# A state-space scan that runs in PSUM, with its products on another engine, for the first of four pairs

**Profiler page.** The page is one execution under the profiler, slowest core; times in us unless marked ns, Lnnn a source line. Parts: engine busy times, 40 slices in busy tenths (PEclk is TensorE's granted clock), DMA queues, the critical chain, the costliest instruction groups (busy, mean ns, idle before and its releaser), DMA issues. The chain is left out here.

```text
span 2639.4 us, 31277 instructions
## 1 busy us (share of the span) xinstructions
PE 2184.3 (83%) x11024; PEld 1329.6 (50%) x11024; DVE 1635.3 (62%) x2717; ACT 1029.5 (39%) x1611; POOL 288.8 (11%) x332
## 2 busy tenths in 40 slices
PE   6999999999999988755568887888797879849994
PEld 4666666666666655532223344434443444636663
DVE  5555555555555566546999899979998983220002
ACT  1222222222222222114765776576658742212220
POOL 1111111111111111100100000000000000310005
PEclk8999999999999999877788887979798886559997
DMA  6000100010000000010111111011001101103333
GB/s 218 1 0 17 41 8 0 17 40 9 0 17 25 23 1 0 1 40 33 38 48 39 38 48 38 18 39 48 32 17 54 48 27 60 43 19 100 100 100 111
DMA packets 57469, 102.55 MB, mean 39 GB/s; under 512 B 7828, under 2 KB 39087, under 8 KB 56832
## 3 DMA queue, kind: packets, MB, share of 16 engines
q1 hardware_dynamic: 54272, 93.67, 10.7%
q0 software_dynamic: 3072, 7.28, 0.9%
HBM read 87.10 MB, written 14.94 MB: 39 GB/s over the span
## 5 line engine op out<-in xcount | busy, mean ns | idle before, releaser
L1772 PE MATMUL pa<-arena 128*128 128x512 f32 x512 | 315.5, 747 | 111.9 <-DVE arena L1347 111.9
L1339 DVE TENSOR_TENSOR_SCAN arena<-arena 128x1024 f32<-128x1024 f32 x128 | 292.2, 2283 | 12.3 <-ACT arena L809 12.0
L1550 PE MATMUL pa<-arena 128*128 128x512 f32 x512 | 228.8, 600 | 12.4 <-DVE arena L1011 11.7
L1772 PEld LDWEIGHTS pa<-arena 128*128 128x128 f32 x512 | 106.2, 227 | 248.8 <-DVE arena L1347 146.6
L1560 PE MATMUL po<-arena 128*128 128x256 f32 x1024 | 230.1, 381 | 0.0
L672 ACT COPY arena<-po 128x512 f32<-128x512 f32 x64 | 37.5, 586 | 463.0 <-PE po L1515 463.0
L525 POOL TENSOR_SCALAR arena<-arena 128x2 f32<-128x2 f32 (+1 forms) x92 | 27.5, 299 | 1648.3 <-DVE arena L1206 934.1
L1560 PEld LDWEIGHTS po<-arena 128*128 128x128 f32 x1024 | 191.2, 189 | 31.9 <-issue 3.5
L793 ACT ACTIVATE arena<-arena 128x510 f32<-128x510 f32 x256 | 170.2, 715 | 60.8 <-DVE arena L1339 54.2
L1481 PE MATMUL pt<-arena 128*128 128x128 f32 x756 | 119.8, 289 | 81.9 <-DMA arena<-rows_to_experts 19.9
L1036 DVE TENSOR_TENSOR arena<-pa,arena 128x512 f32<-128x512 f32 x256 | 158.2, 680 | 26.1 <-PE pa L1495 25.3
(11 more groups left out here) (254 smaller groups left out, 3687.2 us busy)
## 6 DMA issues: line engine op xcount, KB each, us to landing
arena<-bc_rows SPq DMA_DIRECT2D x64, 512.0 KB, 4.3
arena<-in_L_ffn_W SPq DMA_DIRECT2D x16, 1024.0 KB, 7.5
arena<-in_L_attn_W SPq DMA_DIRECT2D x8, 1024.0 KB, 5.3
rows_to_experts<-arena SPq DMA_DIRECT2D x4, 1024.0 KB, 12.4
arena<-rows_to_experts SPq DMA_DIRECT2D x8, 512.0 KB, 8.6
rows_from_experts<-arena SPq DMA_DIRECT2D x8, 512.0 KB, 3.3
arena<-in_x SPq DMA_DIRECT2D x4, 512.0 KB, 7.7
arena<-in_rows SPq DMA_DIRECT2D x8, 256.0 KB, 3.2
```

What stands on the lines that cost most here:

```text
L1339: v.tensor_tensor_scan(h.rearrange(flat), decay.rearrange(flat), h.rearrange(flat), 0.0, ALU.mult, ALU.add).then_inc(scan_done, 1)
L1550: last = mm(pa[(i + 2) % 4][:, :], w1[:, k, ts(i, P)], yT[:, k, :], start=k == 0, stop=k == KC - 1)
L1772: last = mm(pa[c][:, :], ident, uh[i % len(uh)][:, n, :], start=g == 0 and n == 0, stop=g == NS // NG - 1 and n == NG - 1)
```

**Starting point.**

| | us |
|---|---|
| time, median of 3 runs | 2653.42 |
| the profiled execution | 2641.24 |
| its span | 2639.4 |
| TensorE matmul busy in it | 2184.3 (83%) |
| VectorE | 1635.3 (62%) |
| ScalarE | 1029.5 (39%) |
| GpSimd | 288.8 (11%) |
| first pair's units, from VectorE's first product with B to the end of its last product with C | 1252.23 to 1421.68 |

**Task.**

```python
# per pair of sequences: 512 channels x 16 states x 2 x 256 tokens
decay = exp(dt * A)                  # then rounded down to multiples of 2**-15
u     = dt * x * B                   # B, C: one row per state, the same for all channels
h[t]  = decay[t] * h[t - 1] + u[t]   # h = 0 ahead of each sequence
y     = sum over states of h * C
```

**Patch.** It acts on the units of the first pair only. ScalarE's last step writes the decays of one state (128 x 512) into one of three PSUM banks instead of back into `dA`; the decay of 0 at the start of a sequence comes from a fixed value in the step buffer. VectorE's scan takes one bank at a time, with its result in the same bank, and its product with C reads the bank and writes the sum's operand to memory. The product with B is GpSimd's, and GpSimd's deviations for the head work stand between these products.

```diff
+STATISTICS = (0, 8, 21)
+def alone(p, q, n):
+    return p is not None and n is not None and q is None
...
+    state_banks = (pt[1], po[0], po[1])
...                                                       GpSimd
-            if n is not None:
+            if alone(p, q, n):
+                pool.wait_ge(bc_kept, 16)
+                pool.wait_ge(dtx_ready, 2)
+                for one in steps16:
+                    nc.gpsimd.memset(one.rearrange("p n (s t) -> p (n s) t", s=2)[:, :, 0], DECAY_STEPS - 1.0).then_inc(tops_ready, 1)
+                for i in range(UNITS):
+                    g, c = i // IC, i % IC
+                    if c == 0:
+                        pool.wait_ge(rows_in[g % 2], 32 * (g // 2 + 1))
+                    if i >= len(uh):
+                        pool.wait_ge(ysum_done, i - len(uh) + 1)
+                    nc.gpsimd.tensor_tensor(uh[i % len(uh)], dtx[:, c, :].unsqueeze(1).broadcast_to([P, NG, W]), Bs[g % 2], ALU.mult)\
+                        .then_inc(u_ready, 1)
+                    if i - 1 in STATISTICS:
+                        deviations(GROUPS + groups + STATISTICS.index(i - 1) + 1, 0, TT)
+            elif n is not None:
...                                                       ScalarE
-                if i >= len(dA):
+                if i >= len(dA) and not (crossless and p == 0):
                     act.wait_ge(scan_done, UNITS * p + i - len(dA) + 1)
...
+            def decay_banks(i, stepped):
+                step.passed(stepped)
+                if i < 2:
+                    act.wait_ge(tops_ready, i + 1)
+                for half in range(NG):
+                    k = NG * i + half
+                    if k >= len(state_banks):
+                        j = k - len(state_banks)
+                        act.wait_ge((hc_half, hc_ready)[j % NG], j // NG + 1)
+                    a_(state_banks[k % len(state_banks)][:, :], steps16[i % 2][:, half, :], ACT.Copy, scale=-1.0 / DECAY_STEPS, bias=DECAY_TOP)\
+                        .then_inc((da_half, da_ready)[half], 1)
...
-                    decay_value(i, stepped)
+                    (decay_banks if crossless else decay_value)(i, stepped)
...                                                       VectorE
+            def scanned(k):
+                i, half = k // NG, k % NG
+                dve.wait_ge((da_half, da_ready)[half], i + 1)
+                if half == 0:
+                    dve.wait_ge(u_ready, i + 1)
+                bank = state_banks[k % len(state_banks)][:, :]
+                v.tensor_tensor_scan(bank, bank, uh[i % len(uh)][:, half, :], 0.0, ALU.mult, ALU.add).then_inc((scan_half, scan_done)[half], 1)
+            def read_out(k):
+                i, half = k // NG, k % NG
+                dve.wait_ge((scan_half, scan_done)[half], i + 1)
+                v.tensor_tensor(uh[i % len(uh)][:, half, :], state_banks[k % len(state_banks)][:, :], Cs[i // IC % 2][:, half, :], ALU.mult)\
+                    .then_inc((hc_half, hc_ready)[half], 1)
+            def unit_in_banks(i):
+                for k in range(NG * i, NG * i + NG):
+                    scanned(k)
+                    if k:
+                        read_out(k - 1)
+                head(i)
+                if i == UNITS - 1:
+                    read_out(NG * i + NG - 1)
...
-                drive(0)
+                if not alone(p, q, n):
+                    drive(0)
             for i in range(UNITS):
-                if p is not None:
+                if alone(p, q, n):
+                    unit_in_banks(i)
+                elif p is not None:
                     unit(i)
```

More of the change, by code:

```diff
@@ L373, in decoder @@
     u_ready, dtx_ready = sem("u_ready"), sem("dtx_ready")
+    da_half, scan_half, hc_half, tops_ready = sem("da_half"), sem("scan_half"), sem("hc_half"), sem("tops_ready")
     at2T_done, at2T_out = sem("at2T_done"), sem("at2T_out")
@@ L804, in decay_steps @@
                 return step.mark(a_(past_start(steps16[i % 2]), past_start(dA[i % len(dA)]), ACT.Relu, scale=-DECAY_STEPS, bias=const[:, C_MID:C_MID + 1]))
+            crossless = alone(p, q, n)
+            def decay_banks(i, stepped):
[9 more added lines that the diff above has]
+                        .then_inc((da_half, da_ready)[half], 1)
             def decay_value(i, stepped):
```

**Forecast.** VectorE was taken to bound the first pair's units: 0.91 us less on each of 32 units is 29 us, less 9 us given back, leaving 20 us, so 2633 us, between 2622 and 2646.

**Outcome.** Change in run time: -0.39%.

The kernel takes 2640.85 us (median of 6 runs, 2638.25 to 2642.96) against 2651.88 us before (6 runs, 2647.75 to 2653.51): 11.0 us less, ratio 0.9961 with a 95% interval of 0.9951 to 0.9971. The first pair's units, from the end of the last of VectorE's step sizes to the end of its last product with C, take 156.5 us (1255.03 to 1411.49) where they took 169.5 (1252.20 to 1421.68): 13.0 us less. The two spans, 2639.4 and 2636.5 us, differ by only 2.9 us because the profiled executions stood unequally long in the last pair's cross attention, whose code is the same: 147.6 us before and 158.4 after between the same two GpSimd instructions, with VectorE waits after that the profile puts down to "remote".

A forecast was written before the change was run, and what follows sets the result against it.

The forecast's parts named there:

- VectorE sets the pace: In the first pair's 32 units VectorE is never idle, at 4.70 us a unit; its saving is all on the path.
- a half scan on a bank: VectorE's scan of 512 columns in PSUM: half of 2.28 us plus some 0.07 for the bank, 1.21 us.
- a unit 0.91 us shorter: VectorE's unit in the first pair: two half scans and two half products with C, 3.79 us instead of 4.70.
- The 0.07 us: Extra time added for the PSUM bank to half of the 2.28 us scan on VectorE.
- GpSimd held beside VectorE: First pair's units: GpSimd's products stretch to 6.3 us and set the pace, 51 us more, 2704 us; slower had chance 0.09.
- the 9 us to be given back: Loss in the first pair's stage: 4 us for ScalarE, 2 for the product buffers, 3 for GpSimd's deviations and first product.
- ScalarE: 4 us forecast: With three banks ScalarE cannot run units ahead, so its table loads and head work waits show: 4 us.
- The ring of product buffers: TensorE's four sums and GpSimd's product close the ring of three buffers at nearly 3.8 us a unit: 2 us lost.
- the 3.8 us a unit: Pace claimed for the three product buffers, from TensorE's sums of 3.2 us and GpSimd's product of 2.37 us.
- The first product and the deviations: GpSimd's deviations stand between its products and its first product starts the stage later: 3 us lost.

**Why the prediction was right, and where it was wrong.**

The main cause of the gain is that the product with B left VectorE, the engine that sets the pace of the first pair's units: from scan to scan a unit takes 3.44 us instead of 4.45. With that product put back on VectorE and the scans still in PSUM, the kernel took 2663.35 us, 13 us more than before, so scanning in PSUM gains nothing by itself. (Part of the 13 us is that run's order, in which a scan stands straight behind the product that it takes.) Scanning there is what lets GpSimd do the product: with the product on GpSimd and the scan back in memory the kernel took 2685.12 us, 35 us more than before.

The forecast was 2633 us, 20 us less; 2640.85 us, 11.0 us less, lies inside the range from 2622 to 2646 us with half the gain. Two misses partly cancel in it: the unit gained 3 us more in all than forecast, and 10 us more were given back.

- Forecast: VectorE sets the pace, and a faster VectorE unit reaches the end. Right: the stage is 13.0 us shorter, the kernel 11.0.
- Forecast: a half scan on a bank 1.21 us and a unit 0.91 us shorter, 29 us in all. The scan takes 1.22; the unit is 1.01 us shorter, 32 us in all. Slightly too small, since the forecast added up durations, and neighbouring instructions overlap: a product with C of 0.67 us is followed after 0.59. The 0.07 us that the forecast put down to the bank need not be the bank's price: a product of 512 columns in memory, 0.69 us, is also 0.08 us longer than half of one of 1024, 1.23.
- Forecast: GpSimd held beside VectorE, 51 us slower, is unlikely because the scans take one operand from PSUM. Right, and the run with the scans in memory shows the other case: 5.5 us per unit on average late in the stage, single scans of 4.44 us and products with C of 3.20. "SBUF — State Buffer", section "Who interferes with whom", of the Trainium skill says that VectorE and GpSimd share a pair of ports, which one of them has for a whole instruction when VectorE reads two operands in memory beside a GpSimd instruction that reads memory, or when VectorE runs in a two-port mode. The trace agrees on the operands: with both in memory, durations jump by about 2 us, nearly a whole product, and instructions that read a bank keep their 0.67 us. In which mode an instruction ran, no trace here shows.
- The step that failed is the 9 us to be given back; it was 19. The forecast looked at that exclusion only for GpSimd's sake and only in the scans and products. Some of the head work's instructions on VectorE are held too, until GpSimd's product ends. A comparison of 32 columns, with both operands in memory, took 2.26 us instead of 0.19. A maximum of 512 columns, with one, took 2.01 instead of 0.43, while a reciprocal with one kept its 3.35 us and the product beside it its 2.35. With the head work's scalings and additions the holds make 6.7 us, a term that the sum did not have. With GpSimd's products left out these durations went back and the kernel took 2629.86 us, its units 145.4 us instead of 156.5.
- The waits were mis-sized as well, 9 us forecast and 11.8 measured. ScalarE: 4 us forecast, 2.0 measured. The ring of product buffers: 2 us forecast, 3.3 measured in three waits, which went away with a fourth buffer; the 3.8 us a unit that the forecast gave this ring does not follow from its pieces (GpSimd's 2.37, VectorE's 3.79 and TensorE's 3.2 us, one after another over three buffers, give 3.1). The first product and the deviations: 3 us forecast, 2.7 measured. TensorE's results for the head work: 3.9 us measured, for which the sum had no term.
- A fourth product buffer took away all waits for GpSimd but the first, and the kernel still took 2647.43 us, against 2640.85 with three. In the profiled execution the units were 8.6 us longer, since GpSimd's products then came three at a time over VectorE's scaling of the head's rows: four instructions took 5.82 us instead of about 1.4.

What stays open: some 0.8 us of the stage, and the 2 us between its gain of 13.0 us and that of the medians, 11.0, whose 95% interval goes from 7.7 to 13.0. Why the maximum and the scaling, with one operand in memory, are held and the reciprocal is not, no run here shows.

**What to carry to other kernels.**

Before work goes to GpSimd beside a busy VectorE, list every VectorE instruction that runs meanwhile, not only the ones at the pace: each that has two operands in memory can stand still for nearly a whole GpSimd instruction, and so can a scaling or a maximum with one; it counts as busy while it does. For the scans and the products with C, one operand in PSUM avoided it. GpSimd instructions timed or cut so that they do not fall on the others might avoid it as well; that was not tried. A deeper buffer that lets the helper run ahead can cost more than the waits that it removes.

**What the runs showed of the hardware.**

- A scan of 512 columns in place on a PSUM bank takes 1.22 us, that of 1024 columns in memory 2.28. The 0.08 us above half is no sign that the bank is slower, as products in memory show the same step: 0.69 us for 512 columns, 1.23 for 1024.
- Beside a GpSimd product with operands in memory, VectorE's scalings of 256 columns (one operand in memory) took 5.82 us for four instead of about 1.4; a reciprocal of 512 columns and the product beside it kept their 3.35 and 2.35 us.
- The exclusion works both ways: GpSimd's power of four columns took 2.76 us beside scans in memory and 1.03 beside scans in a bank, and its product 3.24 us on average beside scans in memory against 2.37.
- In the last pair's cross attention, whose code is the same in both, the profiled execution before took 147.6 us and that after 158.4, with waits of VectorE of up to 14.6 us that no instruction of the core ended. The four other kernels that were run show such waits there too, up to 12.8 us long, and 158.4 to 159.0 us; what they wait for is not shown.
